# Layer 0 of an attention and feed-forward kernel: scores in two column halves, value projection moved by an iteration, heads reordered

## The chip, the cores and the metric

One Trainium2 chip, one core of it. The metric is device time in microseconds for one execution. The kernel before takes 1706.86 us (median of 3 runs, 1705.76 to 1707.17).

## The reference

Eight sequences of 128 tokens with 512 channels (x) and a context of the same size. Two layers, each a cross-attention and then a feed-forward part, with residual additions. The change lies in the attention of layer 0: 32 query heads, 8 key and value heads, head size 128, rotary embedding on queries and keys.

```python
q = (query @ wq).reshape(bs, s, N_Q_HEADS, D_K).transpose(0, 2, 1, 3)
k = (key @ wk).reshape(bs, s, N_KV_HEADS, D_K).transpose(0, 2, 1, 3)
v = (value @ wv).reshape(bs, s, N_KV_HEADS, D_V).transpose(0, 2, 1, 3)
q = _rope(q)          # x * cos + rot * sin, rot = concat(-x2, x1)
k = _rope(k)
qg = q.reshape(bs, N_KV_HEADS, g, s, D_K)
scores = jnp.einsum('bhgqd,bhkd->bhgqk', qg, k) / scale
masked = jnp.where(mask[:, None, None].astype(bool), scores, -1000000000.0)
w = jax.nn.softmax(masked, axis=-1)
out = jnp.einsum('bhgqk,bhkd->bhgqd', w, v)
return out @ wo       # heads side by side again
```

Here query is the layer-normed x and key and value are the context. Layer 1 has 32 heads without sharing, a position bias and another mask.

## The kernel before

The kernel is written in engine programs with semaphores between them; nothing reorders it. Every fp32 operand of a large product is split into a high part (rounded, written by ScalarE or, for rotated values, VectorE) and a low part (the rest, by VectorE or, for weights, GpSimd), and TensorE adds three products: high x high, high x low, low x high.

Layer 0 runs eight iterations, one for each key and value head (class Grouped): the first is written out, the six middle ones are a hardware loop, and the last is written out, as is an end part. Each iteration has four query heads j = 0 to 3. What every engine does is one list of tokens, `steps(j, kind)`; each engine walks the same list and carries out those tokens that are its own, in that order. A unit u is half of the batch, four sequences, 512 columns. The tokens, with their lines:

- S: scores of a unit on TensorE (L945), into the bank `score[u]`. Each of four sequences takes three matmuls of 128 columns: query high with key high, query high with key low, query low with key high.
- M: VectorE adds the mask to the bank and writes `probs` (L1424), then takes the negated maximum (L1435). E: ScalarE's four exponentials with their sums (L696). N: VectorE's reciprocal (L1440), then GpSimd's normalisation (L1775). T: transposes of the probabilities on TensorE (L978), the high part by ScalarE (L707). L: its low part by VectorE (L1463), one head later.
- Q and K: projections on TensorE (L897), 12 matmuls of 512 columns, of the next head's queries or the next iteration's keys; ScalarE copies the bank's two halves, swapped, into `rot` (L675, L676). D: VectorE multiplies the bank with the cosines (L1378), which frees it; GpSimd multiplies `rot` with the sines (L1770); A: VectorE adds both (L1389); H: VectorE writes the high part (cast, L1397) and the low part (L1400). Both parts of the rotated halves are VectorE's work.
- V: the value projection (L897 too), copied by VectorE into `rows` (L1497). W: its transposes on TensorE (L968), high part by ScalarE (L702), low part by VectorE (L1457).
- PV: probabilities times values for a pair of heads, four units n, on TensorE (L1018); high by ScalarE (L678), low by VectorE (L1369). O: the output product of the pair, eight units of six matmuls (L924), added to `xs` by VectorE (L1451).
- I: a block of weights (QA, QB, KV, O0, O1). ScalarE writes the high part (L646), GpSimd the low part (L1764).

Projections, PV and O share four PSUM banks (`ring`) in token order: a unit waits until VectorE has freed the unit four places earlier (`ring_wait`). The kernel before ends each head with both transposes, starts the next with both score units, then both masks, then exponentials and reciprocals, and only then projects. V stands in head 0 and W in head 1; PV of heads 2 and 3 of the iteration before stands in head 0, its outputs O in head 1; PV of heads 0 and 1 stands in head 2, its outputs in heads 2 and 3. Scores wait on `rope_ready`, the low part of the rotated queries (L1400).

Layer 1 (class Layer) already has the form of scores that the change brings to layer 0. For each sequence, one matmul of 256 columns takes the query's high part over the key's high and low parts (L955) and one of 128 columns its low part (L957):

```python
pe.matmul(score_both[:, t * 2 * S:(t + 1) * 2 * S].rearrange("p (e k) -> p e k", e=2), QT[0][:, at:at + S],
          KT_BOTH[:, :, at:at + S], start=True, stop=False)
mm = pe.matmul(score_both[:, (2 * t + 1) * S:(2 * t + 2) * S], QT[1][:, at:at + S], KT[0][:, at:at + S],
               start=False, stop=True)
```

The 1024 columns take both score banks for one unit, so the second unit's scores wait until VectorE has read the first's (`masked_ready`), and VectorE makes two passes for the sum, L1428 (first half of the columns plus mask) and L1433 (second half added).

## Time and profile before

| | |
|---|---|
| median of 3 runs | 1706.86 us (1705.76 to 1707.17) |
| the profiled execution's own time | 1707.35 us |
| its span, first to last instruction | 1705.4 us |
| mean granted TensorE clock | 0.968 |
| TensorE busy | 1625.7 us, 95% |
| VectorE busy | 1162.2 us, 68% |
| ScalarE busy | 792.6 us, 46% |
| GpSimd busy | 660.1 us, 39% |
| DMA | 68.93 MB, mean 40 GB/s |

Busy times are those of instructions that compute; a wait on a semaphore is idle. Layer 0's attention takes the stretch from 39.6 to 660 us of the span, layer 0's feed-forward part and the start of layer 1 up to some 800 us, and layer 1's attention up to 1640 us. The chain of work that ended last goes 53% over TensorE, mostly by the lines L897, L912 and L924, and 3% over VectorE. Matmuls are pipelined: the length of one in a row is longer than its distance to the next, so the pace is read from start to start.

### The profile page before, as it was taken

How to read it: one execution, taken by the hardware profiler on the slowest of the kernel's cores; microseconds unless marked ns; L12 is line 12 of the kernel's file. 1: busy time of each engine (PE TensorE's matmuls, PEld its weight loads, DVE VectorE, ACT ScalarE, POOL GpSimd, SP SyncE). 2: the span in 40 equal slices, each digit the busy share in tenths (PEclk: the TensorE clock that was granted, in tenths of full speed). 3: DMA queues.
4: the chain of work that ended last, by engine and by line, in shares of the span. 5: the costliest groups of instructions: out<-in, count | busy, mean ns of one | idle time of the engine just before them, and what ended most of it. 6: DMA issues, size and time to landing. Idle time of an engine off the chain costs nothing.

```text
span 1705.4 us, 26891 instructions
## 1 busy us (share of the span) xinstructions
PE 1625.7 (95%) x9066; PEld 1403.6 (82%) x9066; DVE 1162.2 (68%) x2033; ACT 792.6 (46%) x2074; POOL 660.1 (39%) x443
## 2 busy tenths in 40 slices
PE   5899999999999998988999999999999999999977
PEld 4788888888888886767889888898888988889854
DVE  7677877787777877765655556555565556655577
ACT  4455445454555444323445444454445444454432
POOL 3444435344444424744333242332424333343223
PEclk9799999999999998988999999999999999999977
DMA  5101011010111002010110111101111011111001
GB/s 188 37 25 38 25 37 49 25 37 25 37 37 37 25 13 68 13 53 29 37 52 28 51 40 38 52 28 51 40 38 52 26 52 39 39 44 34 26 1 50
DMA packets 27139, 68.93 MB, mean 40 GB/s; under 512 B 4224, under 2 KB 9920, under 8 KB 27104
## 3 DMA queue, kind: packets, MB, share of 16 engines
q1 hardware_dynamic: 26816, 68.29, 12.0%
q8 instruction: 20, 0.33, 0.1%
q10 hardware_dynamic: 288, 0.20, 0.0%
q14 instruction: 15, 0.12, 0.0%
HBM read 66.37 MB, written 2.10 MB: 40 GB/s over the span
## 4 chain that ended last, share of the span: by engine, by line
PE 53%; DVE 3%; POOL 3%; ACT 1%; issue 0%; DVEq 0%
PE ring L897 21%; PE ring L912 11%; PE ring L924 10%; PE ring L997 2%; PE scores L955 2%; PE turned L978 2%; PE ring L1168 1%; PE ring L999 1%; PE scores L957 1%; PE ring L1190 0%; PE ring L1243 0%; POOL prod L1865 0%; POOL PVO L1870 0%; DVE prod L1329 0%; POOL xs L1845 0%
## 5 line engine op out<-in xcount | busy, mean ns | idle before, releaser
L696 ACT ACTIVATE probs<-probs,nmax 128x128 f32<-128x128 f32 x512 | 199.0, 390 | 318.1 <-DVE nmax L1435 318.1
L1775 POOL TENSOR_TENSOR probs<-probs,rsum 128x512 f32<-128x512 f32 x128 | 131.9, 1041 | 540.8 <-DVE rsum L1445 453.4
L924 PE MATMUL ring<-wO_hi,PVO 128*128 128x512 f32 x1024 | 325.0, 392 | 0.0
L924 PEld LDWEIGHTS ring<-wO_hi,PVO 128*128 128x128 f32 x1024 | 192.8, 188 | 42.9 <-POOL wO_lo L1764 0.2
L1451 DVE TENSOR_TENSOR xs<-ring,xs 128x512 f32<-128x512 f32 x256 | 172.0, 687 | 68.9 <-PE ring L924 67.2
L924 PE MATMUL ring<-wO_lo,PVO 128*128 128x512 f32 x512 | 199.9, 390 | 0.0
L707 ACT ACTIVATE PVO<-turned 128x512 fp32r<-128x512 f32 x128 | 72.2, 590 | 180.2 <-PE turned L978 180.2
L912 PE MATMUL ring<-wKV_hi,cT_hi 128*128 128x256 f32 x512 | 149.6, 292 | 0.0
L912 PE MATMUL ring<-wKV_hi,cT_lo 128*128 128x256 f32 x512 | 145.3, 284 | 0.0
L1764 POOL TENSOR_TENSOR wO_lo<-raw,wO_hi 128x1024 fp32r<-128x1024 f32 x33 | 79.0, 2394 | 171.2 <-ACT wO_hi L646 171.2
L912 PE MATMUL ring<-wKV_lo,cT_hi 128*128 128x256 f32 x512 | 145.2, 284 | 0.0
L1770 POOL TENSOR_TENSOR rot<-rot,table 128x512 f32<-128x512 f32 x80 | 107.7, 1346 | 81.6 <-ACT rot L676 81.6
L1369 DVE TENSOR_TENSOR PVO<-ring,PVO 128x512 fp32r<-128x512 f32 x128 | 85.2, 685 | 51.1 <-ACT PVO L678 49.3
L897 PE MATMUL ring<-xT_hi,wQA_hi 128*128 128x512 f32 x256 | 106.3, 415 | 7.0 <-DVE xT_lo L1288 7.0
L924 PEld LDWEIGHTS ring<-wO_lo,PVO 128*128 128x128 f32 x512 | 96.4, 188 | 18.7
L1378 DVE TENSOR_TENSOR prod<-ring,table 128x512 f32<-128x512 f32 x80 | 54.5, 690 | 83.3 <-ACT rot L676 83.3
L945 PE MATMUL scores<-KT,QT_hi 128*128 128x128 f32 x512 | 93.8, 286 | 13.4 <-DVE QT_lo L1400 12.8
L897 PE MATMUL ring<-xT_hi,wQB_hi 128*128 128x512 f32 x256 | 104.8, 409 | 0.0
L1764 POOL TENSOR_TENSOR wQB_lo<-raw,wQB_hi 128x1024 fp32r<-128x1024 f32 x26 | 62.4, 2400 | 106.9 <-ACT wQB_hi L646 106.9
L897 PE MATMUL ring<-xT_lo,wQA_hi 128*128 128x512 f32 x256 | 103.0, 402 | 0.0
L897 PE MATMUL ring<-xT_hi,wQA_lo 128*128 128x512 f32 x256 | 102.9, 402 | 0.0
L897 PE MATMUL ring<-xT_lo,wQB_hi 128*128 128x512 f32 x256 | 101.1, 395 | 0.0
(264 smaller groups left out, 4385.3 us busy)
## 6 DMA issues: line engine op xcount, KB each, us to landing
raw<-in_stream SPq DMA_DIRECT2D x111, 512.0 KB, 3.3
xs<-in_x SPq DMA_DIRECT2D x2, 1024.0 KB, 9.3
table<-in_position_bias SPq DMA_DIRECT2D x32, 64.0 KB, 1.7
out<-xs SPq DMA_DIRECT2D x8, 256.0 KB, 2.1
rot<-in_ctx_t SPq DMA_DIRECT2D x1, 512.0 KB, 7.8
prod<-in_ctx_t SPq DMA_DIRECT2D x1, 512.0 KB, 8.6
neg<-in_ctx_t SPq DMA_DIRECT2D x1, 512.0 KB, 9.0
raw<-in_ctx_t SPq DMA_DIRECT2D x1, 512.0 KB, 9.8
```

The lines of the kernel that those rows point to most:

```text
L696: ins = act.activation(p, p, ACT.Exp, bias=nmax[:, u, t:t + 1], accum_out=ssum[:, u, t:t + 1])
L707: act.activation(turned_to(layer, j)[0][:, u, :], turned[u][:], ACT.Copy).then_inc(pt_hi, 1)
L897: mm = pe.matmul(bank[:], w[a][:, c, :], src[b][:, c, u * HALF:(u + 1) * HALF], start=(c == 0 and k == 0), stop=(c == C - 1 and k == 2))
L912: mm = pe.matmul(bank[:, r * n:(r + 1) * n], cT[a][:, c, b * S:(b + 1) * S], w[e][:, c, :], start=(c == 0 and k == 0), stop=(c == C - 1 an ...
L924: mm = pe.matmul(bank[:], OT[a][:, h, b * S:(b + 1) * S], W["O"][e][:, h * D:(h + 1) * D], start=(h == 0 and k == 0), stop=(h == 1 and k = ...
L945: mm = pe.matmul(score[u][:, t * S:(t + 1) * S], QT[a][:, at:at + S], KT[b][:, at:at + S], start=(k == 0), stop=(k == 2))
L1369: dve.tensor_tensor(lo, bank, hi.bitcast(F32), ALU.subtract).then_inc(ring_freed, 1)
L1378: dve.tensor_tensor(prod[:, unit[2], :].rearrange("p (b t) -> p b t", b=4), ring[ring_bank(layer, i, unit)][:].rearrange("p (b t) -> p b t ...
L1451: dve.tensor_tensor(xs[:, b, :], ring[ring_bank(layer, i, unit)][:], xs[:, b, :], ALU.add).then_inc(ring_freed, 1)
L1764: pool.tensor_tensor(dest_lo, raw[slot][:], dest_hi.bitcast(F32), ALU.subtract).then_inc(w_ready, 1)
L1770: pool.tensor_tensor(r, r, table[:, 1:2, :].to_broadcast([128, 4, HD]), ALU.mult).then_inc(rope_sin, 1)
L1775: pool.tensor_tensor(p, p, rsum[:, u, :].rearrange("p (b a) -> p b a", a=1).to_broadcast([128, 4, S]), ALU.mult).then_inc(p_ready, 1)
```

## The change

It has five parts, all in layer 0's attention.

1. Scores take layer 1's form: a matmul of 256 columns and one of 128 for each sequence, 8 matmuls in place of 12 for a unit, over both score banks; VectorE makes two passes in place of one.
2. The order within a head: first the scores, mask, exponentials and reciprocal of unit 0, then the first projection of the next head (Q, or K in head 3), then scores and mask of unit 1, D of that projection, exponentials and reciprocal of unit 1.
3. V for the next iteration stands in head 3, beside K and Q. The first iteration projects its own V in heads 0 and 1 besides (tokens V with 1) and turns them in head 2, ahead of PV. In the others W stays in head 1.
4. Four of the eight output units of heads 2 and 3 move from head 1 to head 0 (after PV), the others stay. In head 3, the four outputs stand behind all projections. In the last iteration head 3 puts two outputs between the two score units.
5. The KV weights may be overwritten from an iteration's start; in the first iteration after its V.

```diff
-        start = s[0] + m[0] + s[1] + m[1] + low + e[0] + n[0] + e[1] + n[1]
-        q = tagged("Q", (j + 1) % 4)
+        q = tagged("Q", (j + 1) % 4) if j < 3 else tagged("K", 0)
         d, a, h = ([[(x, unit[0], 0)] for unit in q] for x in "DAH")
+        head = s[0] + m[0] + low + e[0] + n[0]
+        start = head + q[0] + s[1] + m[1] + d[0] + e[1] + n[1]
         end = t[0] + t[1]
+        v, own, w = tagged("V", 0), tagged("V", 1), tagged("W", 0)
         if j == 0:
-            v = tagged("V", 0)
-            pv = [[] if opening else [("PV", 1, x)] for x in range(4)]
-            return (item["O1"] + start + q[0] + d[0] + pv[0] + pv[1] + q[1] + d[1] + a[0] + pv[2] + pv[3] + h[0]
-                    + a[1] + v[0] + h[1] + v[1] + item["QA"] + end)
+            pv, o = tagged("PV", 1, 4), tagged("O", 1, B)
+            if opening:
+                return start + q[1] + d[1] + a[0] + own[0] + h[0] + a[1] + h[1] + item["QA"] + end
+            return (item["O1"] + start + pv[0] + pv[1] + q[1] + d[1] + a[0] + pv[2] + pv[3] + h[0]
+                    + a[1] + o[0] + h[1] + o[1] + o[2] + o[3] + item["QA"] + end)
         if j == 1:
...
+            if opening:
+                return start + q[1] + d[1] + a[0] + own[1] + h[0] + a[1] + h[1] + item["KV"] + end
+            return (item["KV"] + start + w[0] + w[1] + q[1] + d[1] + a[0] + o[4] + h[0]
+                    + a[1] + o[5] + h[1] + o[6] + o[7] + end)
...
         if j == 2:
             pv = tagged("PV", 0, 4)
-            return (item["O0"] + start + q[0] + d[0] + pv[0] + pv[1] + q[1] + d[1] + a[0] + pv[2] + pv[3] + h[0]
+            turned_values = w[0] + w[1] if opening else []
+            return (item["O0"] + start + turned_values + pv[0] + pv[1] + q[1] + d[1] + a[0] + pv[2] + pv[3] + h[0]
                     + a[1] + o[0] + h[1] + o[1] + o[2] + o[3] + end)
         if closing:
-            return start + o[4] + o[5] + o[6] + o[7] + end
...
+            return head + o[4] + o[5] + s[1] + m[1] + e[1] + n[1] + o[6] + o[7] + end
+        p = tagged("Q", 0)
+        pd, pa, ph = ([[(x, unit[0], 0)] for unit in p] for x in "DAH")
+        return (item["QB"] + start + q[1] + d[1] + a[0] + h[0] + a[1] + h[1]
+                + p[0] + pd[0] + p[1] + pd[1] + pa[0] + v[0] + ph[0] + pa[1] + v[1] + ph[1]
+                + o[4] + o[5] + o[6] + o[7] + end)
...
                 if u == 1:
 
                     pe.wait_ge(masked_ready, layer.soft(i, j, 0))
+                elif layer is L0 and not (j == 0 and layer.kind(i) == "first"):
+
+                    pe.wait_ge(masked_ready, layer.soft(i, j, 0) - 1)
...
+                s4 = score_both[:].rearrange("p (b e k) -> p b e k", b=4, e=2)
+                dve.tensor_tensor(p4, s4[:, :, 0, :], add, ALU.add).then_inc(half_masked, 1)
+                if layer is L1 and u == 1:
+
+                    inverse_sum(layer, i, j, 0)
+                dve.wait_ge(half_masked, layer.soft(i, j, u))
+                dve.tensor_tensor(p4, s4[:, :, 1, :], p4, ALU.add).then_inc(masked_ready, 1)
```

VectorE at the start of head 0 of a middle iteration, before (L1424 mask, L1435 maximum, L1463 low part of the turned probabilities, L1440 reciprocal, L1378 D):

```order
L1424 TENSOR_TENSOR probs<-scores,neg 128x512
L1435 TENSOR_REDUCE nmax<-probs 128x4
L1417 REGISTER_ALU
L1424 TENSOR_TENSOR probs<-scores,neg 128x512
L1435 TENSOR_REDUCE nmax<-probs 128x4
L1461 REGISTER_ALU
L1463 TENSOR_TENSOR PVO<-turned,PVO 128x512
L1461 REGISTER_ALU
L1463 TENSOR_TENSOR PVO<-turned,PVO 128x512
L1440 RECIPROCAL rsum<-ssum 128x4 x2
```

The same place in the change (L1433 and L1438 are the two passes, L1440 the maximum, L1468 the low part, L1445 the reciprocal):

```order
L1433 TENSOR_TENSOR probs<-scores,neg 128x512
L1438 TENSOR_TENSOR probs<-scores,probs 128x512
L1440 TENSOR_REDUCE nmax<-probs 128x4
L1466 REGISTER_ALU
L1468 TENSOR_TENSOR PVO<-turned,PVO 128x512
L1466 REGISTER_ALU
L1468 TENSOR_TENSOR PVO<-turned,PVO 128x512
L1445 RECIPROCAL rsum<-ssum 128x4
L1426 REGISTER_ALU
L1433 TENSOR_TENSOR probs<-scores,neg 128x512
L1438 TENSOR_TENSOR probs<-scores,probs 128x512
L1440 TENSOR_REDUCE nmax<-probs 128x4
```

The first reciprocal, which waits for the first unit's exponentials, moved ahead of the second unit's mask; D (L1387) and the second reciprocal follow the last row.

TensorE in head 2 of the first iteration, in the change, from the end of the second unit's scores (L959, L961) on; L977 are the transposes of the values, L1027 the first two PV units, L906 the projection of head 3's queries:

```order
L959 MATMUL scores<-KT,QT_hi 128x256
L961 MATMUL scores<-KT,QT_lo 128x128
L977 MATMUL turned<-ident,rows 128x128 x8
L1027 MATMUL ring<-PVO 128x256 x12
L906 MATMUL ring<-xT_hi,wQB_hi 128x512
```

Before, the transposes of the values stood in head 1, between the two query projections, and PV in head 2 between them too.

## Rows read from the trace of the kernel before

**Rows 1.** Windows: us of stretch, busy us by engine, granted clock, DMA share, GB/s
```profile
62.60:66.00 3.40, 3.40 (x13) 2.92 (x13) 3.10 (x6) 2.34 (x12) 1.33 (x1) 0.50 0.27 101
...
76.30:86.50 10.20, 8.80 (x33) 8.03 (x34) 7.28 (x12) 3.30 (x16) 1.40 (x2) 0.50 0.16 51
...
119.20:578.80 459.60, 456.10 (x2546) 394.35 (x2545) 366.28 (x601) 234.86 (x643) 200.84 (x138) 1.00 0.10 34
...
578.80:635.20 56.40, 55.91 (x322) 48.70 (x321) 43.28 (x74) 27.27 (x79) 18.55 (x14) 1.00 0.06 19
```

**Rows 2.** PE timeline (start, length): first values projection; transposes that close five heads
```profile
348.27 1.03 PE L978 MATMUL turned<-ident,probs 128*128 128x128 f32 x8
...
360.87 0.40 PE L897 MATMUL ring<-cT_hi,wKV_hi 128*128 128x512 f32 x1
...
366.34 1.04 PE L978 MATMUL turned<-ident,probs 128*128 128x128 f32 x8
...
387.49 1.04 PE L978 MATMUL turned<-ident,probs 128*128 128x128 f32 x8
...
404.87 1.03 PE L978 MATMUL turned<-ident,probs 128*128 128x128 f32 x8
...
424.84 1.04 PE L978 MATMUL turned<-ident,probs 128*128 128x128 f32 x8
```

**Rows 3.** PE timeline: two score units of layer 0, one of layer 1, and what follows
```profile
311.68 0.42 PE L945 MATMUL scores<-KT,QT_hi 128*128 128x128 f32 x2
...
314.68 0.40 PE L897 MATMUL ring<-xT_lo,wQB_hi 128*128 128x512 f32 x1
...
921.60 0.28 PE L955 MATMUL scores<-KT,QT_hi 128*128 128x256 f32 x1
...
922.76 0.40 PE L897 MATMUL ring<-cT_lo,wQA_hi 128*128 128x512 f32 x1
```

**Rows 4.** DVE timeline, layer 1: second mask pass, reduction; reduction, reciprocal
```profile
923.75 0.69 DVE L1433 TENSOR_TENSOR probs<-scores,probs 128x512 f32<-128x512 f32 x1
...
924.48 0.69 DVE L1435 TENSOR_REDUCE nmax<-probs 128x4 f32<-128x512 f32 x1
...
928.03 0.69 DVE L1435 TENSOR_REDUCE nmax<-probs 128x4 f32<-128x512 f32 x1
...
930.43 0.18 DVE L1442 RECIPROCAL sinv<-ssum 128x4 f32<-128x4 f32 x1 [1.12 <-ACT probs L696]
```

**Rows 5.** ACT timeline: rope halves in layer 0; exponentials and next copy in layer 1
```profile
356.20 0.59 ACT L675 ACTIVATE rot<-ring 64x512 f32<-64x512 f32 x1
...
928.75 0.40 ACT L696 ACTIVATE probs<-probs,nmax 128x128 f32<-128x128 f32 x1 [1.42 <-DVE nmax L1435]
...
930.31 0.57 ACT L678 ACTIVATE KT<-ring 128x512 fp32r<-128x512 f32 x1
```

**Rows 6.** DVE timeline, layer 0, head 0 of a middle iteration: D, A, two lows, cast
```profile
357.53 0.69 DVE L1378 TENSOR_TENSOR prod<-ring,table 128x512 f32<-128x512 f32 x1 [1.14 <-ACT rot L676]
...
361.64 1.20 DVE L1389 TENSOR_TENSOR prod<-prod,rot 128x512 f32<-128x512 f32 x1
...
362.76 1.28 DVE L1369 TENSOR_TENSOR PVO<-ring,PVO 128x512 fp32r<-128x512 f32 x2
...
363.96 1.77 DVE L1397 CAST QT_hi<-prod 128x512 fp32r<-128x512 f32 x1
```

**Rows 7.** POOL timeline, same head: rope product, then the lower part of QA
```profile
360.99 1.30 POOL L1770 TENSOR_TENSOR rot<-rot,table 128x512 f32<-128x512 f32 x1 [2.07 <-ACT rot L676]
...
363.05 2.39 POOL L1764 TENSOR_TENSOR wQA_lo<-raw,wQA_hi 128x1024 fp32r<-128x1024 f32 x1 [0.76 <-ACT wQA_hi L646]
```

**Rows 8.** PE timeline, first iteration: first scores of heads 1 (second half) and 2
```profile
61.75 0.44 PE L945 MATMUL scores<-KT,QT_hi 128*128 128x128 f32 x2 [0.71 <-DVE QT_lo L1400]
...
77.70 0.69 PE L945 MATMUL scores<-KT,QT_hi 128*128 128x128 f32 x2 [5.51 <-DVE QT_lo L1400]
```

**Rows 9.** PE timeline, last iteration: the transposes of head 3
```profile
643.46 1.03 PE L978 MATMUL turned<-ident,probs 128*128 128x128 f32 x8
```

More of the change, by code:

```diff
@@ L78, in steps @@
             pv = tagged("PV", 0, 4)
-            return (item["O0"] + start + q[0] + d[0] + pv[0] + pv[1] + q[1] + d[1] + a[0] + pv[2] + pv[3] + h[0]
+            turned_values = w[0] + w[1] if opening else []
+            return (item["O0"] + start + turned_values + pv[0] + pv[1] + q[1] + d[1] + a[0] + pv[2] + pv[3] + h[0]
                     + a[1] + o[0] + h[1] + o[1] + o[2] + o[3] + end)
         if closing:
-            return start + o[4] + o[5] + o[6] + o[7] + end
-        k = tagged("K", 0)
-        kd, ka, kh = ([[(x, unit[0], 0)] for unit in k] for x in "DAH")
-        return (item["QB"] + start + k[0] + kd[0] + k[1] + kd[1] + ka[0] + kh[0] + ka[1] + kh[1]
-                + q[0] + d[0] + q[1] + d[1] + a[0] + o[4] + o[5] + h[0] + a[1] + o[6] + h[1] + o[7] + end)
+            return head + o[4] + o[5] + s[1] + m[1] + e[1] + n[1] + o[6] + o[7] + end
[4 more added lines that the diff above has]
+                + o[4] + o[5] + o[6] + o[7] + end)
     def kind(self, i):
@@ L472, in freed_by @@
             if name == "KV":
-                return layer.ring(i, ("V", 0, layer.v_units - 1))
+                if layer is L0 and layer.kind(i) != "first":
+                    return layer.ring(i, None)
+                return layer.ring(i, ("V", 1 if layer is L0 else 0, layer.v_units - 1))
             if layer.shared_kv:
@@ L766, in _ @@
             attention(L0)
-            free = {"F0": L0.ring(7, ("Q", 1, 1)), "F1": L0.ring(7, ("Q", 3, 1)), "W3a": L0.ring(7, ("V", 0, 1)),
+            free = {"F0": L0.ring(7, ("Q", 1, 1)), "F1": L0.ring(7, ("Q", 3, 1)), "W3a": L0.ring(7, None),
                     "W3b": L0.ring(8, ("O", 1, B - 1)), "F2": FFN_RING + 4, "F3": FFN_RING + 8}
@@ L940, in scores @@
                     pe.wait_ge(ring_freed, i * len(layer.units) + (layer.loop_ring + layer.units.index(unit) + 1 - len(layer.units)))
-                if layer is L0:
-                    for t in range(4):
-                        at = (4 * u + t) * S
-                        for k, (a, b) in enumerate(PARTS):
-                            mm = pe.matmul(score[u][:, t * S:(t + 1) * S], QT[a][:, at:at + S], KT[b][:, at:at + S],
-                                           start=(k == 0), stop=(k == 2))
-                    mm.then_inc(s_filled, 1)
-                    return
                 if u == 1:
                     pe.wait_ge(masked_ready, layer.soft(i, j, 0))
+                elif layer is L0 and not (j == 0 and layer.kind(i) == "first"):
+                    pe.wait_ge(masked_ready, layer.soft(i, j, 0) - 1)
                 for t in range(4):
@@ L959, in scores, with turned_after @@
                 mm.then_inc(s_filled, 1)
+            def turned_after(i):
+                return 2 if L0.kind(i) == "first" else 1
             def turn_values(layer, i, n):
-                pe.wait_ge(ring_freed, layer.ring(i, ("V", 0, n)))
-                pe.wait_ge(pt_ready, layer.soft(i, 0, n))
+                if layer.kind(i) == "first":
+                    pe.wait_ge(ring_freed, layer.ring(i, ("V", 1, n)))
+                pe.wait_ge(pt_ready, layer.soft(i, turned_after(i) - 1, n))
                 for t in range(4):
@@ L973, in turn_probs @@
                 pe.wait_ge(p_ready, layer.soft(i, j, u))
-                if layer is L0 and j == 1:
+                if layer is L0 and j == turned_after(i):
                     pe.wait_ge(v_ready, layer.count(i, ("W",), ("W", 0, u), 0))
```

14 lines of the change are left out of this document (1 added, 13 removed).

## The prediction, made before the changed kernel ran

> **What bounds the kernel now.** I read the table of stages first [rows 1]. In the six middle iterations of layer 0 (119.2 to 578.8 us) TensorE is busy 456.1 of 459.6 us at full clock, VectorE 366.3 (80%). So TensorE sets the pace there, and one iteration takes 459.6 / 6 = 76.6 us. Next I read the PE timeline for the transposes that close each head [rows 2]: from 348.27, the heads 0, 1 and 2 take 18.1, 21.15 and 17.4 us, and head 3 takes 19.95. VectorE does about 61 us of work in the 76.6, so it has room on average. The question is whether it has room head by head.
>
> **The change, part by part.** Times are set against the profiled execution: span 1705.4, its own time 1707.35, which is 0.5 us above the median 1706.86. A difference under 0.2% (3.4 us) can't be told from none.
>
> *Scores on TensorE.* A projection's 512-column matmuls start 0.228 apart (24 from 360.87 to 366.34, [rows 2]). Two score units take 311.68 to 314.68 less one such pitch, 2.77 us for 24 matmuls; a unit of the new form stands in layer 1, 921.60 to 922.76 less 0.23, so 0.93 for 8 [rows 3]. In both forms a unit's end is the start of what follows it. A head saves 2.77 - 1.86 = 0.91 us of TensorE, the four heads of an iteration 3.6, the 32 heads 29 us.
>
> *Values.* V of group i+1 now stands in head 3 of iteration i; the first iteration projects two groups and the last none. Two V units are 360.87 to 366.34, 5.47 us [rows 2]. The total stays, but head 0 loses 5.47, takes over four output units from head 1 (24 matmuls of the same width, 5.45), and head 3 gains 5.47. TensorE's heads become 16.4, 14.3, 16.4 and 24.5 us, if nothing waits: 71.6. The rotated halves are written by VectorE in both kernels (cast and subtraction), so no cost is put there.
>
> *VectorE: one more pass and a longer chain.* I lay out one head from m, the start of its first mask pass; TensorE has started the head 1.1 us earlier. The twin of this code runs in layer 1 [rows 4]: the reduction follows the second pass by 0.73 (923.75 to 924.48), the first pass being of the same form, and the reciprocal comes 2.40 after its reduction began (928.03 to 930.43), as it waits for four exponentials. Independent passes follow each other every 0.6 us (362.76 to 363.96 for two, [rows 6]). The new order puts the reciprocal of the first half ahead of the mask of the second, so the two waits no longer overlap: mask m to m+2.05; two turned lows to m+3.25; reciprocal at m+3.85; second mask m+4.05, its reduction m+5.5; D at m+6.1; second reciprocal at m+7.9. Before, both reciprocals were done about 5 us after the first mask. ScalarE starts 0.72 after the reduction and is free 1.56 later [rows 4, 5], at m+7.8; then it copies two banks (0.5 each) and the rope halves of the second Q unit, whose D follows their start by 1.33 (356.20 to 357.53, [rows 5, 6]): D at m+10.2. The following add A takes 1.12 instead of 0.6, since GpSimd multiplies at the same time (361.64 to 362.76, while GpSimd runs from 360.99 for 1.30), and a cast that meets the weights of QA on GpSimd ends only after them (363.96 for 1.77; GpSimd 363.05 for 2.39) [rows 6, 7].
>
> So head 0: D 10.2, A, two lows to 13.1, a cast held by GpSimd's QA (12.25 to 14.65) to 14.95, then subtraction, A, O, cast and subtraction, three O: VectorE is free at m+19.6. Head 1: 10.2, A 1.72, O 0.6, H 1.05, A 0.6, O 0.6, H 1.05, two O 1.2: m+17.0. Head 2: as head 0 without the held cast: m+18.2. TensorE needs only 16.4, 14.3 and 16.4 for them. These three heads are now paced by VectorE: head 1's masks start 3.3 us and head 2's about 3 us behind TensorE's own schedule, where 2.2 (scores of the second half) and 1.8 (the first PV unit) could be borne. In head 2 the fourth PV unit needs the bank of the first, freed at m+8.4+0.7 = m+9.1; TensorE then has the PV unit (six of 256 columns, 0.7), four O (5.45) and the transposes (0.8, from 348.27 to the scores) left, so it ends head 2 at m+16.1. Head 3 has 24.5 us of TensorE against some 23 of VectorE and takes the lag back.
>
> One middle iteration: 1.1 + 19.6 + 17.0 + 16.1 + 24.5 = **78.3 us**, against 76.6: +1.7, six times +10. TensorE saves 3.6 and 6.7 us of it idle.
>
> *First iteration.* The wait of 5.5 us at 77.70 [rows 8] for rotated queries shrinks, as a V unit now stands in each of heads 0 and 1: the scores of head 2 start near 73.7. But both groups' V are in it (+5.47), and its values are turned in head 2, directly ahead of the PV units that need them: the second W low ends at m+9.7, with m = 75.3, so PV starts at 85.0 and TensorE idles 6 us. Head 3 then ends near 121.4 against 119.2: +2.2.
>
> *Last iteration.* Heads 0 to 2 carry no V: 1.1 + 18.2 + 17.0 + 16.1 = 52.4 against 56.4 [rows 1]: -4.0. In head 3 the transposes wait for the second normalisation, m+7.9+0.2+1.0 with m 2 us late: they end near 11.4, before 643.46 + 0.8 - 635.2 = 9.1 [rows 1, 9]: +2.3. Net -1.7.
>
> *New waits.* The first scores of a head also wait for the previous mask, done long before; nothing queues behind that. The second scores wait for the first mask: the lag above. The KV weights are freed at an iteration's start instead of after V: ScalarE's copy in head 1 waits no longer than before. DMAs are the same in number and order; their slots have a head of lead. Layer 1 is unchanged.
>
> *Clock.* The sum so far is +10 + 2.2 - 1.7 = +10.5. The middle iterations run at full clock because TensorE idles under 0.6 us in each. Where it idled, the granted clock went to 0.50 (the 1.2 GHz level): 62.6 to 66.0, after an idle gap of 0.71 us between score units (61.75), and 76.3 to 86.5 after 5.5 us [rows 1, 8]. The new idle is longer than the first: 1.2 to 1.7 us at a time, once or twice in each of heads 1 and 2. Such a stretch of 3.4 us costs 1.7 us where TensorE sets the pace (the outputs of head 2 and head 3) and nothing where VectorE does. Lower end 0, upper end the long form of 10.2 us, 5.1 us in each of seven iterations, 36. I take one short stretch in three of eight iterations, 5 us, since most of the idle lies where VectorE leads. The Trainium skill, "TensorE: Matmul & The Clock Gate", under "A second HAM failure mode: psum-queue depth-cycling", says that small idles between groups of matmuls can make the clock go up and down. By that rule most iterations would pay, and the sum would lie nearer the upper end; the row at 62.6 agrees with it.
>
> Total: 1707.35 + 10.5 + 5 = **1723 us**.
>
> **The rivals.** *A: TensorE stays the bound and the kernel gets faster.* If nothing waits, 29 us go: 1678. For it: 80% busy VectorE leaves 93 us in the middle, and 48 more passes of 0.6 to 0.7 need 33. Against it: the waits for exponentials. It decides at the length of VectorE's path through heads 0 and 1: 36.6 us as laid out; at 34.9 an iteration takes the old 76.6, and the three heads together must lose another 5 us before all of the gain is there. Halfway is 1693.
>
> *B: lag and saving cancel.* If the held cast of head 0 (1.8) is met by GpSimd at another time, an iteration takes 76.5, and with no half-clock stretch 1707 results.
>
> *C: the clock falls in most iterations.* With the long form, 1718 + 36 = 1754; with two short ones in each iteration where TensorE leads, 1718 + 8 x 3.4 = 1745.
>
> *D: the change doesn't do what it says.* That VectorE takes over a rotated half would shorten ScalarE's path; the instructions show no such move, so nothing is given to it.
>
> **How the numbers follow.** My forecast (VectorE paces heads 0 to 2, up to 1740) 0.61; A 0.17, of which the full gain is a third; B 0.10; C 0.12. Faster 0.17, same 0.10, slower 0.73. The range is 1695 to 1745: it leaves out the full form of A and the long form of C. The forecast's own range is 1712 to 1740.
>
> **What would show it.** Right: score units of 0.9 us on TensorE; VectorE's new pass x64, 0.69 each; idle of TensorE before the second scores and the first PV unit of head 2 of over 1 us, put down to VectorE; ScalarE's PV copies directly behind the second exponentials; an iteration near 78.3 us; a 6 us gap before the first PV at about 79; half-clock stretches between 119 and 579. Wrong: an iteration under 75 us, masks that start within 2 us of TensorE's head in heads 1 and 2, or reciprocals that wait for nothing.

## The result, and the profile after

The change makes the kernel slower: 1742.61 us (median of 4 runs, 1738.25 to 1744.66) against 1707.01 for the kernel before on the same chip (1705.76 to 1709.34). The ratio is 1.0204 [1.0185, 1.0224]. The forecast of 1723 had the direction right and the range of 1695 to 1745 holds the time, but the growth is 35.6 us where the forecast had 16.

The head of the page of the changed kernel (span and instructions; then busy us, share of the span and instructions by engine):

```profile
span 1742.9 us, 26456 instructions
...
PE 1622.8 (93%) x8810; PEld 1386.7 (80%) x8810; DVE 1228.4 (70%) x2097; ACT 792.9 (45%) x2074; POOL 660.1 (38%) x443
```

TensorE is busy for 2.9 us less than before (1622.8 us against 1625.7; part of what the new scores save is spent again at half clock), so the 37.5 us that the span has gained (1742.9 against 1705.4) are idle time or time at half clock. The stages say where it is.

Windows of the kernel after (start:end, length; busy us and instructions of PE, PEld, DVE, ACT, POOL; granted clock, DMA share, GB/s). The first is six middle iterations, shifted by 0.8 us against the transposes that close them; the others are two stretches at half clock:

```profile
129.85:617.46 487.61, 459.07 (x2355) 384.39 (x2354) 418.45 (x649) 235.37 (x643) 200.74 (x138) 0.97 0.10 32
...
253.50:256.90 3.40, 3.40 (x15) 3.11 (x14) 2.80 (x6) 2.28 (x9) 2.28 (x2) 0.50 0.00 0
...
332.00:338.80 6.80, 6.33 (x25) 5.94 (x26) 5.06 (x9) 4.51 (x19) 2.29 (x2) 0.50 0.02 7
```

The six middle iterations take 487.6 us against 459.6 [rows 1], 28.0 more. TensorE is idle 28.5 us there; before it was 3.5. The granted clock is 0.97 and no longer 1.00. One short stretch of 3.4 us or one double stretch of 6.8 us at 0.50 (the 1.2 GHz level) falls in each of these iterations. The rest of the growth comes from two places: the first iteration's end (the transposes of its head 3) moves from 118.4 to 129.1, +10.6, and the last iteration takes 69.0 us against 66.2, +2.8. In the rest of the kernel 3.9 us come back: TensorE stands at half clock there for 78 us in all, where it was 83, which makes some 2.6 of them by an estimate (half of 5.3 us); the rest I did not trace. The sum is 28.0 + 10.6 + 2.8 - 3.9 = 37.5.

The PE timeline of the kernel after, the transposes that close five heads, from the end of one iteration to the end of the next (start, length, engine, line, operation):

```profile
209.77 1.03 PE L987 MATMUL turned<-ident,probs 128*128 128x128 f32 x8
...
227.13 1.03 PE L987 MATMUL turned<-ident,probs 128*128 128x128 f32 x8
...
243.41 1.03 PE L987 MATMUL turned<-ident,probs 128*128 128x128 f32 x8
...
265.77 1.04 PE L987 MATMUL turned<-ident,probs 128*128 128x128 f32 x8
...
290.56 1.03 PE L987 MATMUL turned<-ident,probs 128*128 128x128 f32 x8
```

The heads take 17.36, 16.28, 22.36 and 24.79 us where rows 2 have 18.1, 21.15, 17.4 and 19.95. Head 0 has given its values projection to head 3 and taken four output units from head 1, and head 2 is 5 us longer than before although its TensorE work has shrunk. Over the six iterations it takes between 22.2 and 23.4.

The PE timeline again, the instructions ahead of which TensorE idled in heads 1 and 2, and in the first iteration (the bracket holds the idle time and what ended it):

```profile
232.65 0.39 PE L959 MATMUL scores<-KT,QT_hi 128*128 128x256 f32 x1 [0.78 <-DVE probs L1438]
...
233.97 1.26 PE L977 MATMUL turned<-ident,rows 128*128 128x128 f32 x8 [0.18 <-DVE PVO L1468]
...
251.67 0.39 PE L959 MATMUL scores<-KT,QT_hi 128*128 128x256 f32 x1 [2.95 <-DVE probs L1438]
...
90.33 2.90 PE L1027 MATMUL ring<-PVO 128*128 128x256 f32 x12 [4.92 <-DVE PVO L1462]
```

The second scores wait for VectorE's second pass over the first ones (L1438): 0.78 us in head 1 and 2.95 us in head 2. In the first iteration TensorE idles 4.92 us before the first PV unit, which waits for the turned values.

The DVE timeline of the kernel after from head 0's first mask (211.71) through head 1's (231.19) to head 2's (250.22), L1440 being the maximum, L1445 the reciprocal, L1398 A, L1406 the cast and L1409 the low part of the rotated queries:

```profile
211.71 0.69 DVE L1433 TENSOR_TENSOR probs<-scores,neg 128x512 f32<-128x512 f32 x1
...
213.16 0.69 DVE L1440 TENSOR_REDUCE nmax<-probs 128x4 f32<-128x512 f32 x1
...
215.56 0.18 DVE L1445 RECIPROCAL rsum<-ssum 128x4 f32<-128x4 f32 x1 [0.52 <-ACT probs L705]
...
217.11 0.69 DVE L1440 TENSOR_REDUCE nmax<-probs 128x4 f32<-128x512 f32 x1
...
219.52 0.18 DVE L1445 RECIPROCAL rsum<-ssum 128x4 f32<-128x4 f32 x1 [1.12 <-ACT probs L705]
...
222.40 1.21 DVE L1398 TENSOR_TENSOR prod<-prod,rot 128x512 f32<-128x512 f32 x1
...
224.72 1.76 DVE L1406 CAST QT_hi<-prod 128x512 fp32r<-128x512 f32 x1
...
231.19 0.68 DVE L1433 TENSOR_TENSOR probs<-scores,neg 128x512 f32<-128x512 f32 x1
...
246.28 2.81 DVE L1409 TENSOR_TENSOR QT_lo<-prod,QT_hi 128x512 fp32r<-128x512 f32 x1
...
250.22 0.67 DVE L1433 TENSOR_TENSOR probs<-scores,neg 128x512 f32<-128x512 f32 x1
```

And the POOL timeline of the same stretch, the lower part of the block of weights O0:

```profile
246.15 2.40 POOL L1769 TENSOR_TENSOR wO_lo<-raw,wO_hi 128x1024 fp32r<-128x1024 f32 x1 [3.65 <-ACT wO_hi L655]
```

Masks of heads 0, 1 and 2 are 19.48 and 19.03 us apart. The first reciprocal starts 2.40 us after its maximum began, the second too: two round trips over ScalarE, one behind the other. The cast at 224.72 is held by GpSimd's QA (1.76 us against 0.42 elsewhere). The subtraction at 246.28 takes 2.81 us where its like takes 0.69: it began 0.13 us after GpSimd's 2.40 us on O0 and ended 0.54 behind it. It is the last work on head 2's queries, and only two output additions of VectorE stand between it and head 2's mask. I call such a meeting, in which a VectorE instruction takes the longer for a GpSimd one beside it, a collision. This one happens in all six middle iterations (165.60, 246.28, 327.08, 408.85, 490.65, 572.52, each 2.81 to 2.83), in the first (74.29, 2.71) and in the last (651.76, 2.80). In the kernel before, no middle iteration has it, but the first one has, beside a GpSimd O0 that runs from 74.67 for 2.42 us. The DVE timeline of the kernel before:

```profile
74.93 2.71 DVE L1400 TENSOR_TENSOR QT_lo<-prod,QT_hi 128x512 fp32r<-128x512 f32 x1
```

The waits of PE in the middle iterations of the kernel after (operation, what it waited for: us, times, longest):

```profile
PE scores L959 <- DVE probs L1438: 22.6, 12, 3.0
...
PE ring L1027 <- DVE PVO L1378: 2.7, 6, 0.5
```

22.6 of TensorE's 28.5 idle microseconds are one wait: the second scores behind VectorE's pass. It comes twice in an iteration, with 0.8 us in head 1 and 3.0 us in head 2.

### The profile page after: what moved, and what is told of

Its sections match the earlier page's. It is cut to its first block, busy times and chain, and to the rows that moved or that the text cites. A ratio compares the mean times of both kernels' runs of the same rounds, so it can differ in the third digit from the quotient of the medians.

```text
span 1742.9 us, 26456 instructions
## 1 busy us (share of the span) xinstructions
PE 1622.8 (93%) x8810; PEld 1386.7 (80%) x8810; DVE 1228.4 (70%) x2097; ACT 792.9 (45%) x2074; POOL 660.1 (38%) x443
## 3 DMA queue, kind: packets, MB, share of 16 engines
q1 hardware_dynamic: 26816, 68.29, 11.8%
## 4 chain that ended last, share of the span: by engine, by line
PE 52%; DVE 3%; POOL 2%; ACT 1%; issue 0%; DVEq 0%
PE ring L906 20%; PE ring L921 11%; PE ring L933 10%; PE ring L1006 2%; PE scores L959 2%; PE turned L987 2%; PE ring L1177 1%; PE ring L1008 1%; PE scores L961 1%; PE ring L1199 0%; PE ring L1252 0%; POOL prod L1870 0%; DVE xT_lo L1297 0%; POOL PVO L1875 0%; DVE prod L1338 0%
## 5 line engine op out<-in xcount | busy, mean ns | idle before, releaser
L959 PE MATMUL scores<-KT,QT_hi 128*128 128x256 f32 x512 | 134.9, 341 | 43.9 <-DVE probs L1438 27.6
L959 PEld LDWEIGHTS scores<-KT,QT_hi 128*128 128x128 f32 x512 | 100.3, 196 | 55.3 <-DVE probs L1438 27.7
L1378 DVE TENSOR_TENSOR PVO<-ring,PVO 128x512 fp32r<-128x512 f32 x128 | 85.4, 685 | 59.4 <-ACT PVO L687 57.7
L961 PE MATMUL scores<-KT,QT_lo 128*128 128x128 f32 x512 | 116.5, 228 | 0.0
L906 PE MATMUL ring<-xT_hi,wQA_hi 128*128 128x512 f32 x256 | 106.5, 416 | 7.1 <-DVE xT_lo L1297 7.1
L906 PE MATMUL ring<-xT_hi,wQB_hi 128*128 128x512 f32 x256 | 107.5, 420 | 0.0
L961 PEld LDWEIGHTS scores<-KT,QT_lo 128*128 128x128 f32 x512 | 102.1, 199 | 2.5
L906 PE MATMUL ring<-xT_lo,wQB_hi 128*128 128x512 f32 x256 | 103.7, 405 | 0.0
L906 PE MATMUL ring<-xT_hi,wQA_lo 128*128 128x512 f32 x256 | 103.2, 403 | 0.0
```

The source lines that it names most:

```text
L906: mm = pe.matmul(bank[:], w[a][:, c, :], src[b][:, c, u * HALF:(u + 1) * HALF], start=(c == 0 and k == 0), stop=(c == C - 1 and k == 2))
L1378: dve.tensor_tensor(lo, bank, hi.bitcast(F32), ALU.subtract).then_inc(ring_freed, 1)
```

## The experiments

Eleven kernels ran in three groups (one to four, five to eight, nine to eleven), each group beside the kernel before on a chip of its own. Ratios are to the kernel before on the same chip. Edits are shown against the changed kernel where nothing else is said. The 0.2% bound of the prediction is used for "same".

### Which part of VectorE's chain costs the time

**One: the reciprocal of the first half behind the mask of the second.** My theory was that the two round trips to ScalarE pace the heads.

```diff
-        head = s[0] + m[0] + low + e[0] + n[0]
-        start = head + q[0] + s[1] + m[1] + d[0] + e[1] + n[1]
+        head = s[0] + m[0] + low + e[0]
+        start = head + q[0] + s[1] + m[1] + n[0] + d[0] + e[1] + n[1]
...
-            return head + o[4] + o[5] + s[1] + m[1] + e[1] + n[1] + o[6] + o[7] + end
+            return head + o[4] + o[5] + s[1] + m[1] + n[0] + e[1] + n[1] + o[6] + o[7] + end
```

> The change with one order undone: VectorE's first reciprocal stands behind the second unit's mask again, so the waits for the two sets of exponentials overlap. Theory V (VectorE's chain through heads 0 to 2 sets the pace): the path from the first mask to the second reciprocal falls from 7.9 to about 7.1 us where VectorE is late, a middle iteration from 81.3 to about 79, in all about 1729 us against 1743 for the change. Rival P (TensorE lost its time to the moved value projection and to the half clock, whatever VectorE's order is): within 3 us of the change.

Measured: 1710.02 us, ratio to before 1.0028 [1.0015, 1.0041]. A middle iteration takes 76.6 us (128.22 to 587.98 for six), its heads 17.1, 16.1, 18.8 and 24.6. The waits of PE in the same six iterations of this kernel:

```profile
PE scores L959 <- DVE probs L1438: 9.9, 12, 0.8
```

The wait of 22.6 us has become 9.9, its longest 0.8. One token moved by one place gives back 32.6 us, where I had expected 14. It does two things at once: the two round trips overlap, and VectorE comes to head 1's last subtraction early enough to miss GpSimd's O0 (it takes 0.69 us in each middle iteration). No half-clock stretch is left there. Experiment two tells the two things apart.

**Two: O0 made later.** This takes away the collision and leaves the two round trips.

```diff
-            return (item["O0"] + start + turned_values + pv[0] + pv[1] + q[1] + d[1] + a[0] + pv[2] + pv[3] + h[0]
+            return (head + item["O0"] + q[0] + s[1] + m[1] + d[0] + e[1] + n[1] + turned_values + pv[0] + pv[1] + q[1] + d[1] + a[0] + pv[2] + pv[3] + h[0]
```

> The change, with the weight block O0 converted behind the first reciprocal of head 2 instead of at its start, so that GpSimd's 2.4 us no longer meet the last subtraction of rotated queries of head 1 (2.81 us in place of 0.69 at 246.28). Theory V: head 1's VectorE path falls from 19.0 to 17.0 us, a middle iteration by 2, in all 14 to 16 us: about 1728. Rival P: VectorE's held instruction is only time that it would wait anyway, within 3 us of the change (1740 to 1745).

Measured: 1721.12 us, 1.0083 [1.0065, 1.0101]. The windows and waits of its six middle iterations:

```profile
127.80:599.40 471.60, 448.42 (x2355) 372.51 (x2354) 406.16 (x649) 235.57 (x643) 200.35 (x138) 1.00 0.10 34
```

```profile
PE scores L959 <- DVE probs L1438: 9.9, 12, 0.9
...
PE ring L1027 <- DVE PVO L1378: 9.0, 12, 1.1
```

471.6 / 6 = 78.6 us an iteration, beside the 78.3 of the prediction: with the collision away, an iteration takes what the sum had. The first masks stand 19.5 and 16.9 us apart in heads 0 and 1 (19.6 and 17.0 in the prediction). In all it came out 7 us below what I had expected. The heads take 17.4, 16.3, 20.05 and 24.85, and the clock is 1.00. So the +28.0 of the change's middle iterations splits into +12.0 for the chain (471.6 - 459.6) and 16.0 for the collision and what comes with it. The subtraction's own 2.1 us make 12.6 of these over six iterations; the remaining 3.4 fit the half-clock stretches, which went with it: iterations of the change with one short stretch are 2.15 us longer than here, those with a double one 3.2. No run varied the clock alone, so this last split is argued and not shown. Of experiment one's gain in the middle (487.6 - 459.8 = 27.8), the collision and the clock are thus 16.0 and the overlap of the round trips the other 11.8.

**Three: the old scores in the new order.** Twelve matmuls for a unit in a bank of its own and one mask pass, all else as in the change.

```diff
+                if layer is L0:
+                    for t in range(4):
+                        at = (4 * u + t) * S
+                        for k, (a, b) in enumerate(PARTS):
+                            mm = pe.matmul(score[u][:, t * S:(t + 1) * S], QT[a][:, at:at + S], KT[b][:, at:at + S],
+                                           start=(k == 0), stop=(k == 2))
+                    mm.then_inc(s_filled, 1)
+                    return
...
+                    dve.tensor_tensor(p4, score[u].rearrange("p (b k) -> p b k", b=4), add, ALU.add).then_inc(masked_ready, 1)
```

> The change's order and value projection with the old scores: 12 matmuls in a unit, one mask pass, two separate banks, so no second scores wait for the first mask. Theory V: TensorE needs 0.91 us more in a head, VectorE 1.46 less in a head and no longer collides with O0; an iteration of 76 to 78 us, 1710 to 1722 in all, faster than the change although TensorE has 29 us more to do. Rival P (the order and the moved values cost the time): over 1740; if TensorE's work mattered as such, the change plus 29, 1770.

Measured: 1708.77 us, 1.0016 [1.0002, 1.0030], within 0.2% of before and a little under what I expected. Its middle iterations:

```profile
128.90:586.80 457.90, 456.06 (x2547) 393.57 (x2545) 369.00 (x601) 235.22 (x643) 204.03 (x138) 1.00 0.10 35
```

TensorE is back at 456 of 458 us. Without the second pass and the shared banks (this run takes both away together) the new order costs nothing in the middle; its first iteration still ends 9.7 us later than before, and its last takes 62.1 us against 66.2.

**Four: the cast of the rotated values on ScalarE.** It takes ten casts of 0.42 us from VectorE in an iteration, and with them the one that GpSimd holds.

```diff
+            def rotated_high(layer, i, unit):
+
+                act.wait_ge(rope_sum, rope_count(layer, i, unit))
+                act.activation(destination(layer, unit)[0], prod[:, unit[2], :], ACT.Copy).then_inc(rope_hi, 1)
...
-                dve.tensor_copy(hi, p).then_inc(rope_hi, 1)
```

> The change with the high part of the rotated queries and keys written by ScalarE instead of VectorE, the low part still by VectorE: 80 casts of 0.42 to 1.96 us leave VectorE, and a handover to ScalarE is added. Theory V: about 0.9 us less in each head, some 20 us in all, about 1723, if ScalarE answers at once. Rival: the handover (VectorE waits for ScalarE between add and subtraction, 0.6 us of copy and 0.2 of signalling each) takes back what the cast cost: within 5 us of the change.

Measured: 1699.94 us, 0.9966 [0.9950, 0.9981], faster than before. Its middle iterations:

```profile
123.30:578.50 455.20, 441.01 (x2353) 373.66 (x2352) 368.44 (x588) 272.81 (x703) 198.48 (x138) 1.00 0.10 35
```

VectorE has 368.4 us of work, about what it had before the change, and TensorE is busy for 441.0 of 455.2. The heads take 17.4, 14.5, 19.4 and 24.6. The effect is 43 us, twice what I expected: I had priced the casts alone. In the trace of this kernel every subtraction of the middle iterations takes its 0.69 us, so the collision at O0 is gone, with QA's and one at the keys of head 3 (in the change a cast of 1.40 us and a subtraction of 1.67 beside QB), and so are the half-clock stretches. How the 43 us divide among these was not separated.

### The parts of the change alone

**Seven: the new scores alone,** put into the kernel before with the two passes, no token moved. Against the kernel before:

```diff
-                        for k, (a, b) in enumerate(PARTS):
-                            mm = pe.matmul(score[u][:, t * S:(t + 1) * S], QT[a][:, at:at + S], KT[b][:, at:at + S],
-                                           start=(k == 0), stop=(k == 2))
...
+                elif layer is L0 and not (j == 0 and layer.kind(i) == "first"):
+
+                    pe.wait_ge(masked_ready, layer.soft(i, j, 0) - 1)
...
-                    dve.tensor_tensor(p4, score[u].rearrange("p (b k) -> p b k", b=4), add, ALU.add).then_inc(masked_ready, 1)
...
+                dve.tensor_tensor(p4, s4[:, :, 0, :], add, ALU.add).then_inc(half_masked, 1)
```

> The kernel before with the new scores and the two mask passes alone, no token moved. Both units' scores then follow each other directly, so the second waits for both passes of the first mask: it starts about 2.5 us after the first instead of 0.93, 0.65 us later than in the kernel before. Theory V: slower than before, 1728 to 1740, mostly by TensorE waiting for the line of the second pass. Rival (TensorE's 29 us are to be had when nothing is moved): about 1680.

Measured: 1789.39 us, 1.0482 [1.0448, 1.0516], slower by far than the whole change and a clear miss. The waits of PE in a stretch as long as six iterations of the change:

```profile
PE scores L950 <- DVE probs L1424: 49.2, 22, 2.9
```

The first scores need both banks, and the second scores stand right behind them. So TensorE waits until VectorE has worked off what it still has of the head before and made both passes. Before, the two units had a bank each and TensorE ran ahead by the whole of the second. An iteration takes 88.1 us, and in six of them TensorE stands at half clock 16 times, for 75 us in all. The new order is thus no extra of the change: without TensorE work between the two units the new scores cost more than they save.

**Eight: the values moved, with the old scores and the old start of a head.** Against experiment three:

```diff
-        start = head + q[0] + s[1] + m[1] + d[0] + e[1] + n[1]
+        start = s[0] + m[0] + s[1] + m[1] + low + e[0] + n[0] + e[1] + n[1] + q[0] + d[0]
```

> The kernel before with the moved value projection and outputs alone: old scores, one mask pass, both score units and masks together at the head's start. Theory V: the move costs about 8 us in the first iteration (two groups' values, PV waits for the turned values) and gives 6 back in the last, and the middle ones take 75.9 to 76.6: 1702 to 1710, no clear difference from before. Rival P (the moved values cost the change its time): over 1720.

Measured: 1713.43 us, 1.0051 [1.0035, 1.0067], above the 1702 to 1710 that I expected and below the rival's 1720. The first iteration ends at 129.6, +11.2; the middle takes 462.7, +3.1; the last 60.1, -6.1. The move of V is what makes the first iteration long, whatever the scores are.

### What the best order gives

**Five: one, two and four together.** Against experiment four, the edits of one and two (O0 behind the first half of head 2).

```diff
-            return (item["O0"] + start + turned_values + pv[0] + pv[1] + q[1] + d[1] + a[0] + pv[2] + pv[3] + h[0]
+            return (head + item["O0"] + q[0] + s[1] + m[1] + n[0] + d[0] + e[1] + n[1] + turned_values + pv[0] + pv[1] + q[1] + d[1] + a[0] + pv[2] + pv[3] + h[0]
```

> The change with all three edits at once: reciprocal behind the mask, O0's weights behind the first exponentials of head 2, high parts of rotated values by ScalarE. Theory V: the effects overlap, since they shorten the same path, so less than their sum (33 + 22 + 43 us against the change); head 2 falls from 19.4 us (casts by ScalarE alone) to about 17.5, a middle iteration from 75.9 to 74, in all about 1688, and TensorE waits for VectorE under 0.5 us a time. If the three were independent: 1645, below what TensorE's own work allows (71.6 us an iteration).

Measured: 1699.53 us, 0.9968 [0.9956, 0.9979]: nothing beyond experiment four, where I expected 12 us more. Head 2 takes 19.5 us. Putting O0 between the two exponentials also puts ScalarE's copy of it there, 1.05 us that the second exponentials wait for. The later O0 removed a collision that experiment four had removed already, so only its harm was left; experiment nine tests this.

**Six: five, with the values of the first iteration turned ahead of the second scores.**

```diff
-            return (head + item["O0"] + q[0] + s[1] + m[1] + n[0] + d[0] + e[1] + n[1] + turned_values + pv[0] + pv[1] + q[1] + d[1] + a[0] + pv[2] + pv[3] + h[0]
+            return (head + item["O0"] + q[0] + turned_values + s[1] + m[1] + n[0] + d[0] + e[1] + n[1] + pv[0] + pv[1] + q[1] + d[1] + a[0] + pv[2] + pv[3] + h[0]
```

> As the three together, and in the first iteration the values are turned ahead of the second scores of head 2, behind its first projection, instead of directly ahead of the PV units that need them (TensorE idled 4.92 us there at 90.33 in the change). Theory: 3 to 5 us less than the three together, about 1684. If the first iteration is bound by VectorE's path anyway, no difference.

Measured: 1696.27 us, 0.9955 [0.9939, 0.9971]. The first iteration ends at 120.38 against 123.26, 2.9 us earlier. The total falls by 3.3, within the 3 to 5 that I expected though just inside the 0.2% bound, so it is the trace that carries this.

**Nine: one and four, the values turned early, O0 back at the start of head 2.** Against experiment six:

```diff
-            return (head + item["O0"] + q[0] + turned_values + s[1] + m[1] + n[0] + d[0] + e[1] + n[1] + pv[0] + pv[1] + q[1] + d[1] + a[0] + pv[2] + pv[3] + h[0]
+            return (item["O0"] + head + q[0] + turned_values + s[1] + m[1] + n[0] + d[0] + e[1] + n[1] + pv[0] + pv[1] + q[1] + d[1] + a[0] + pv[2] + pv[3] + h[0]
```

> As the run with values turned earlier, but O0's weights back at the start of head 2: with ScalarE's casts VectorE no longer lags into that place, while behind the first exponentials the 1.04 us copy held up the second ones. Theory V: head 2 of a middle iteration falls from 19.5 to about 18.7 us, the iteration from 75.7 to 74.9, in all about 1691, the fastest so far. Rival: GpSimd's O0 then meets VectorE's adds again and nothing is won (1696).

Measured: 1686.47 us, 0.9880 [0.9859, 0.9902]. It computes the whole reference and beats both kernels. Windows and waits of its six middle iterations:

```profile
120.85:568.15 447.30, 440.45 (x2356) 373.56 (x2354) 367.29 (x589) 272.77 (x703) 197.97 (x138) 1.00 0.10 35
```

```profile
PE ring L1038 <- DVE PVO L1389: 3.1, 12, 0.4
...
PE scores L970 <- DVE probs L1448: 2.4, 6, 0.4
```

74.55 us an iteration, heads of 17.1, 14.6, 18.3 and 24.6. TensorE is busy 98.5% of the time at full clock, and the waits for VectorE are down to 3.1 and 2.4 us in six iterations. Against experiment six head 2 falls from 19.5 to 18.3 and the six iterations by 6.8 us, more than I expected: here the earlier O0 is the better one.

**Ten: nine with the old scores,** by the edit of experiment three:

```diff
+                            mm = pe.matmul(score[u][:, t * S:(t + 1) * S], QT[a][:, at:at + S], KT[b][:, at:at + S],
+                                           start=(k == 0), stop=(k == 2))
```

> The same kernel with the old scores: 12 matmuls, one mask pass, separate banks. It tells what the new form of scores is worth once VectorE has been relieved. Theory V: TensorE sets the pace here, 75.2 us of its own work in a middle iteration, 75.5 with small waits, in all about 1697, so the new form is worth some 5 us of its 29. Rival (TensorE's saving counts in full): 29 us slower than the new form in the same order.

Measured: 1691.66 us, 0.9918 [0.9899, 0.9937]. So the new scores are worth 5.2 us where VectorE keeps up, out of 29 us of TensorE's time that they save. The heads show where the rest goes: with the new scores head 1 takes 14.6 instead of 15.4 and head 3 24.6 instead of 25.4, but head 2 takes 18.3 instead of 17.4, held by VectorE.

**Eleven: the cast on ScalarE in the kernel before,** the edit of experiment four alone:

```diff
+                        elif unit[0] == "H":
+                            rotated_high(layer, i, unit[1])
...
-                dve.tensor_copy(hi, p).then_inc(rope_hi, 1)
```

> The kernel before with the high part of rotated values written by ScalarE, nothing else. Theory V: before, TensorE sets the pace, so VectorE's relief changes only the first iteration: 1702 to 1707, no more than 4 us. Rival (the cast costs time wherever it stands): 20 us or more faster, as it was worth 43 us in the change.

Measured: 1711.81 us, 1.0035 [1.0021, 1.0050], 5 us slower, which neither my expectation nor its rival had. The PE timeline, head 0's scores in the first middle iteration and in the second:

```profile
118.67 0.44 PE L956 MATMUL scores<-KT,QT_hi 128*128 128x128 f32 x2 [0.35 <-DVE QT_lo L1410]
...
120.74 0.44 PE L956 MATMUL scores<-KT,QT_hi 128*128 128x128 f32 x2 [0.51 <-DVE QT_lo L1410]
...
195.55 0.44 PE L956 MATMUL scores<-KT,QT_hi 128*128 128x128 f32 x2 [0.33 <-DVE QT_lo L1410]
...
197.62 0.44 PE L956 MATMUL scores<-KT,QT_hi 128*128 128x128 f32 x2 [0.51 <-DVE QT_lo L1410]
...
198.34 0.58 PE L956 MATMUL scores<-KT,QT_hi 128*128 128x128 f32 x2
```

ScalarE's cast takes 0.63 us where VectorE's takes 0.42, with a handover to ScalarE and one back. TensorE now waits twice for the query's low part, 0.35 and 0.51 us, where it waited once before, 0.42 to 0.49 us. From 198.4 on it stands at half clock for 3.4 us, and so it does in the next four middle iterations and in the last one, but not in the first middle iteration, which has the same two waits. There head 0 takes 18.7 us, in the others 20.3, against 18.1 before. So the waits cost 0.6 us, and the half-clock stretch 1.6. The middle is 10 us longer than before; some 5 us of it come back behind layer 0's attention, where 73 us stand at half clock instead of 83. The same edit is worth -43 us in the change and +5 before it.

## Why the prediction was right in direction and wrong in size

The step that failed is the term for GpSimd's O0, which the sum put at nothing: in head 1 of each middle iteration a late VectorE runs into it, and with the clock that goes with it this makes 16.0 of the 18.0 us that the middle missed (experiment two). The first iteration missed 8.4 us and the last 4.5. In detail:

- **TensorE's saving: right in size, not in what it buys.** A score unit takes 0.87 to 0.93 us, but where VectorE keeps up it is worth 5.2 us (experiments nine and ten).
- **VectorE paces heads 0 to 2: right.** Experiment three removes the second pass, experiment one lets the two round trips overlap, and each brings the kernel back to some 76.5 us an iteration. The new pass takes 0.69 us, 64 times, and both reciprocals come 2.40 us behind their maximum, as the twin in layer 1 [rows 4] said.
- **TensorE's own heads, 16.4, 14.3, 16.4 and 24.5: the first two too short.** The prediction's own terms give 18.1 - 0.91 - 5.47 + 5.45 = 17.2 for head 0 and 21.15 - 0.91 - 5.45 = 14.8 for head 1, in all 73.0 and not 71.6. Experiment nine, with small waits, takes 17.1 and 14.6. The sum of 78.3 does not use these two, but the lag does: head 1's masks stand some 2.4 us behind TensorE's schedule and not 3.3, and the wait there was 0.8 us, under the 1.2 to 1.7 of the prediction.
- **Head 0, m+19.6: right.** Measured 19.48, with the cast held by QA for 1.76 us [rows 6, 7].
- **Head 1, m+17.0: this is the step that failed.** Measured 19.03. The sum had GpSimd's collision where it stood before the change (QA in head 0) and none at O0, since in the middle iterations before the change VectorE was done with head 1 when O0 came. I had worked out that VectorE falls over 3 us behind, and did not ask what it then runs into. The trace of the kernel before showed the answer in its first iteration, where VectorE was late: 2.71 us at 74.93. The 2.1 us in each of six iterations are 12.6 of the 18.0 us that the middle missed. The Trainium skill, "SBUF — State Buffer", under "Who interferes with whom", says that a VectorE instruction with two SBUF inputs contends with a GpSimd instruction that reads SBUF, for a pair of ports that is locked, and that the order of issue decides which of them blocks. The trace agrees: the subtraction, begun 0.13 us after GpSimd's 2.40 us, takes 2.81 us instead of 0.69 and ends 0.54 us behind it.
- **Head 2, TensorE's end at m+16.1: right.** 266.56 - 250.22 = 16.34. That it ends 56.0 us into the iteration, where the forecast had 53.8, is its first mask coming later.
- **Head 3, 24.5: right.** 24.79.
- **An iteration of 78.3 us: missed, 81.3.** Without the collision it is 78.6 (experiment two).
- **The clock, one short stretch in three of eight iterations: too low.** There is one in each middle iteration, of 3.4 us in three of them and of 6.8 in the other three, always in head 2. A head that VectorE paces hides much of it: iterations with 6.8 us take about 81.8 us, those with 3.4 about 80.75. In experiment eleven, where TensorE sets the pace, 3.4 us at half clock cost 1.6. The price is some 3.4 us in the middle by difference.
- **The first iteration, +2.2: wrong, +10.6.** The wait for rotated queries did not shrink (5.90 us against 5.51), and the scores of head 2 came at 77.06 instead of 73.7. Two collisions stand right before them: a cast of 1.97 us beside the KV weights (72.29) and the subtraction of 2.71 us beside O0 (74.29), together 3.6 us more than usual. The first mask is 3.8 us late by this. The second waits another 1.5 us for its scores, which TensorE makes at half clock (76.0 to 83), so PV starts at 90.33 instead of 85.0, behind a gap of 4.92 us (6 forecast). Another 3.1 us are lost from there to the end, where 6.8 us stand at half clock from 89.7 on, worth 3.4 by an estimate. That makes the 8.4 us. In sum, though, both kernels stand at half clock for 27.3 us between 30 us of the span and the end of this iteration, so it is not more half clock that makes it longer than before. Experiments three and eight end it 9.7 and 11.2 us late with the old scores too, so the moved values (5.47 us of V and the gap ahead of PV) bring most of it whatever the form of the scores.
- **The last iteration, -1.7: wrong, +2.8.** Two terms failed. Heads 0 to 2 take 55.3 us where the forecast had 52.4; they meet O0 too (651.76, 2.80 us), and in experiment two, without it, they take 52.3. Head 3 takes 12.9 us where the forecast had 11.4 and the kernel before 9.1: two output additions of VectorE (1.26 us) stand between the first reciprocal and the second mask there, which I had left out, so the second mask starts at m+5.1 instead of m+4.05, and GpSimd's second normalisation starts at 683.85 after a wait of 4.07 us for the reciprocal. With the old scores this iteration takes 62.1 us in the new order and 60.1 in the old one, 4 and 6 less than before.
- **The rivals.** A (TensorE stays the bound) did not happen in the change, but its condition was well put: it asked for a VectorE path of under 34.9 us through heads 0 and 1, and experiments four and nine have 34.0 and 33.4 and get faster. B named the right cause, the meeting with GpSimd, with the wrong sign: the lag did not dissolve a collision (QA's is still there, 1.76 us), it made another. C was half right: a stretch in all six middle iterations, but the price stays far from the 36 us of its long form.

That the range of 1695 to 1745 holds the time is in part luck: the misses of 18.0, 8.4 and 4.5 us, in which the clock is counted, were partly paid back by 3.9 us in the rest of the kernel and by the 5 us that the forecast had put in for the clock. What stays open: the half clock by itself. It was seen to come and go with gaps, never varied alone, and experiment eleven shows the same gaps with it and without.

## What to carry to other kernels

When a sum says that an engine falls behind by some microseconds, lay its late instructions over the other engines' timeline once more: new meetings cost as much as the lag itself, and they vanish together with it, so that a token moved by one place can move the kernel by 32 us. A matmul form that saves TensorE time but puts two units into one pair of banks needs other TensorE work between the units, and a VectorE that can release the first in that time. Try an edit again after each other edit: the cast on ScalarE and the later O0 both changed sign with what stood around them.

## What the runs showed of the hardware

- A VectorE subtraction of 128x512 with both inputs in SBUF, begun 0.13 us after a GpSimd subtraction of 2.40 us, took 2.81 us instead of 0.69. A cast, begun 0.92 us after another of 2.40 us, took 1.76 instead of 0.42.
- In experiment eleven two gaps of 0.35 and 0.51 us, 2.1 us apart, ahead of runs of short score matmuls, were followed by 3.4 us at 1.2 GHz in five middle iterations (195.55 and 197.62 the first), and by none in another (118.67 and 120.74). Single gaps of 0.42 to 0.49 us at the same place in the kernel before had none, nor had gaps of up to 0.8 us ahead of the longer form in experiment one. In the change the gaps of 2.95 us and more in head 2 (251.67) each have 3.4 or 6.8 us at half clock beside them.
- A stretch of 3.4 us at half clock cost 1.6 us where TensorE set the pace (head 0 of experiment eleven, 20.3 us against 18.7).
